# Value products between the first expert stage and the queries, and a rebuilt prologue, in a two-layer fused block

### What does this kernel compute?

```python
x = x + tanh(g_xattn[0]) * L0_xattn(layernorm(x), ctx, lens)   # the prologue
x = x + tanh(g_ffn[0])   * L0_ffn(layernorm(x))                # 8 gated experts, top 2
x = x + tanh(g_xattn[1]) * L1_xattn(layernorm(x), ctx)         # cross attention, 16 heads
x = x + tanh(g_ffn[1])   * L1_ffn(layernorm(x))                # latent attention, 8 experts

# L0_xattn: a projection of the normed tokens plus a decayed copy of one context row per token
h = rmsnorm(embeds, g_res) @ W_in.T + b_in
h_patch = rmsnorm(patch_embeds, g_init)            # decayed scan, then gathered by cumsum(lens)
# L0_ffn: every expert is computed for every token and weighted
top_vals, top_idx = top_k(x @ Wg + bg, 2);  w = softmax(top_vals)
y[e] = ((x @ W0[e] + b0) * silu(x @ W1[e] + b1)) @ W2[e] + b2
# L1_xattn: the keys and values come from the context alone, not from x
q = x @ Wq;  k, v = split(ctx @ Wkv)
out = layernorm(softmax(q k^T) v @ Wout)
```

### What does the change do?

The context's weights come as two chunks of key columns ahead of the first experts and two chunks of value columns behind them. The value products go between the last products of the expert stage and the queries, one of their quarters among these last products, one cut in two around the layer norm's turning. The routing weights are computed beside the first expert, the two of them by a tanh of half the difference of the two best logits. The raw buffers get two more places, lent by split buffers that are not yet in use. In the prologue the small vectors are loaded as rows on one or a few partitions and turned or spread by TensorE, the order on ScalarE and VectorE is another, and the first layer norm's inverse root is computed on VectorE by two Newton steps. Later chunks move in the orders of GpSimd and ScalarE.

```diff
     RAW, SPLIT = 4, 8
+    LENT = 2
-    KV, FFN0, Q, OUT, FFN1 = 0, KC, KC + 3 * E, KC + 3 * E + 1, KC + 3 * E + 2
+    HALVES = KC // 2
+    KEYS, FFN0, VALUES = 0, HALVES, HALVES + 3 * E
+    Q, OUT, FFN1 = VALUES + HALVES, VALUES + HALVES + 1, VALUES + HALVES + 2
...
     def on_vector(self, i):
-        if i < self.FFN0:
-            return i in (1, 3)
-        if i < self.Q:
+        if i < self.FFN0 + 3:
+            return i in (self.FFN0, self.FFN0 + 1)
+        if i < self.VALUES:
             return (i - self.FFN0) % 3 == 2
-        return i in (self.OUT, self.FFN1 + 1)
+        return i == self.OUT
...
+    def inverse_roots(self, dve, out, var, eps, tmp):
...
+        for step in self.STEPS:
+            link([dve.scalar_tensor_tensor(out=t[b], in0=y[b], scalar=minus_half[b], in1=y[b], op0=ALU.mult, op1=ALU.mult) for b in both][-1])
+            link([dve.scalar_tensor_tensor(out=y[b], in0=t[b], scalar=step, in1=y[b], op0=ALU.add, op1=ALU.mult) for b in both][-1])
...
     def load_rows(self, act):
-        act.dma_start(self.ginit[:, :], A["L0_xattn_g_init"][0:D].partition_broadcast(P)).then_inc(self.s_rows, 16)
-        act.dma_start(self.bin_row[:, :], A["L0_xattn_b_in"].partition_broadcast(P)).then_inc(self.s_rows, 16)
...
+        act.dma_start(self.rows[0:1, 0, :], row(A["L0_xattn_g_init"][0:D])).then_inc(self.s_rows, 16)
+        act.dma_start(self.rows[0:1, 1, :], row(A["L0_xattn_b_in"])).then_inc(self.s_rows, 16)
...
         def _(pe):
+            dp.turn_columns(pe)
             dp.sum_lengths(pe)
...
-            S.keep_clock(pe, 3, 2)
             dp.turn_weights(pe)
-            S.keep_clock(pe, 3, 2)
-            dp.turn_tokens(pe)
-            S.keep_clock(pe, 3, 2)
+            dp.spread_rows(pe)
+            S.keep_clock(pe, 7, 4)
             kv.keys(pe, 0, low=False)
             dp.products(pe)
...
             pe.wait_ge(n0.s_lo, 1)
             gate0.logits(pe)
-            for q in range(2):
-                kv.values(pe, q)
-            gate0.turn_weights(pe)
-            for q in range(2, 4):
-                kv.values(pe, q)
-            gate0.biases(pe, kv_used=KC)
             for n in range(N0 + LAG):
-                if n < 2:
-                    pe.wait_ge(kv.s_vlo, 3 + n)
+                if n == 1:
+                    pe.wait_ge(gate0.s_sub, 1)
+                    pe.wait_ge(biases.s_cols, 2)
                 if n < N0:
                     ffn0.up(pe, n)
+                if n == N0:
+                    kv.values(pe, 0)
+                if n == LAG:
+                    pe.wait_ge(kv.s_klo, 1)
+                if n == 4:
+                    pe.wait_ge(kv.s_klo, 4)
                 if n >= LAG:
                     ffn0.down(pe, n - LAG)
-            S.keep_clock(pe, 0, 16)
+                if n == 6:
+                    gate0.turn_weights(pe)
+                if n == 8:
+                    gate0.biases(pe)
+            kv.values(pe, 1)
+            pe.wait_ge(ffn0.s_y, NT * (E - 1))
+            kv.values(pe, 2, 0)
             nx.turn(pe)
-            S.keep_clock(pe, 0, 5)
+            kv.values(pe, 2, 1)
+            kv.values(pe, 3)
             cross.queries(pe)
+            pe.wait_ge(kv.s_vlo, 4)
             cross.null_scores(pe, 0)
...
         def _(pool):
...
-            W.low(pool, REST)
+            pool.wait_ge(nx.s_lo, 1)
+            for i in range(REST, REST + 3):
+                W.low(pool, i)
             for b in range(NT):
                 cross.null_values(pool, b)
+            W.low(pool, REST + 3)
...
-            for i in range(REST + 1, Stream.N):
-                if not W.on_vector(i):
-                    W.low(pool, i)
+            pool.wait_ge(n2.s_lo, 1)
+            for i in range(REST + 4, Stream.N):
+                W.low(pool, i)
...
         def _(dve):
...
+                if n < 4:
+                    kv.keys_low(dve, n)
+                if n in (0, 1):
+                    gate0.choose(dve, n)
                 if n == 1:
+                    gate0.differ(dve)
+                if n == 4:
+                    gate0.two_weights(dve)
```

More of the change, by code:

```diff
@@ L118, in link @@
         self.chain.link(ins)
+    GUESS = 0x5f376908
+    STEPS = 1.50087896, 1.50000057
+    def inverse_roots(self, dve, out, var, eps, tmp):
+        both, link = range(NT), self.link
+        t = [tmp[:, b, 0:1] for b in both]
+        minus_half = [tmp[:, b, 1:2] for b in both]
+        y = [out[:, b:b + 1] for b in both]
+        for b in both:
+            dve.tensor_scalar(minus_half[b], var[:, b, :], eps, -0.5, ALU.add, ALU.mult)
+        link([dve.tensor_scalar(t[b], var[:, b, :], eps, None, ALU.add) for b in both][-1])
+        link([dve.tensor_scalar(y[b].bitcast(I32), t[b].bitcast(I32), -0.5, float(self.GUESS), ALU.mult, ALU.add) for b in both][-1])
+        for step in self.STEPS:
+            link([dve.scalar_tensor_tensor(out=t[b], in0=y[b], scalar=minus_half[b], in1=y[b], op0=ALU.mult, op1=ALU.mult) for b in both][-1])
+            link([dve.scalar_tensor_tensor(out=y[b], in0=t[b], scalar=step, in1=y[b], op0=ALU.add, op1=ALU.mult) for b in both][-1])
     def want_table(self, act, func):
@@ L141, in __init__ @@
         rows = lambda m: m.rearrange("(k p) c -> p k c", p=P)
-        self.sources = [[rows(A["L1_xattn_Wkv"][k * P:(k + 1) * P, :])] for k in range(KC)]
+        context = lambda i, at: [rows(A["L1_xattn_Wkv"][2 * i * P:2 * (i + 1) * P, at:at + INNER])]
+        self.sources = [context(i, 0) for i in range(self.HALVES)]
         for e in range(E):
             self.sources += [[rows(A[n][e])] for n in ("L0_ffn_W1", "L0_ffn_W0", "L0_ffn_W2")]
+        self.sources += [context(i, INNER) for i in range(self.HALVES)]
         self.sources += [[rows(A["L1_xattn_Wq"])], [rows(A["L1_xattn_Wout"])]]
@@ L202 @@
 class Depool:
-    WINB, IDXB, ZB, OUTB = 4, 5, 6, 7
-    CONSTS = 10
+    WINB, IDXB, ZB, OUTB = 0, 1, 2, 3
+    CONSTS = 11
+    LENGTHS, COLUMNS, HOT, STEP, DIFF = 1, 2, 3, 4, 5
+    LEN, RES = 0, NT
     def __init__(self, S, c, A):
@@ L210, in __init__ @@
         self.ctx = c.sb("ctx", [P, NT, CTX])
-        self.lens = c.sb("lens", [P, NT], I32)
-        self.lensf = c.sb("lensf", [P, NT])
+        self.lens = c.sb("lens", [NT, P], I32)
+        self.lensf = c.sb("lensf", [NT, P])
+        self.gres = c.sb("gres", [KD, P])
+        self.graw = c.sb("graw", [1, 4])
+        self.rows = c.sb("rows", [1, 2, D])
+        self.cols = c.sb("cols", [P, NT + KD])
         self.bidx = c.sb("bidx", [P, 3, NT])
@@ L238, in __init__ @@
         self.cg = c.sb("cg", [P, NT, D])
[L239 to L243, removed]
+        (self.s_len, self.s_win, self.s_ctx, self.s_rows, self.s_index, self.s_counted, self.s_decay, self.s_wT,
+         self.s_wTs, self.s_ssq, self.s_z, self.s_zt, self.s_ztc, self.s_pick, self.s_out, self.s_var, self.s_root) = (
+            c.sem(n) for n in ("len", "win", "ctx", "rows", "index", "counted", "decay", "wT", "wTs", "ssq", "z", "zt",
+                               "ztc", "pick", "out", "var", "root"))
     def load(self, sp):
         A, S = self.A, self.S
-        for b in range(NT):
-            sp.dma_start(self.lens[:, b:b + 1], A["mask_BxS2_if0"][b].rearrange("(p a) -> p a", a=1)).then_inc(self.s_len, 16)
         sp.dma_start(S.x[:, :, :], A["x"].rearrange("b p d -> p b d")).then_inc(S.s_x, 16)
@@ L303, in mean_squares, with root, turn_columns, spread_rows @@
         dve.tensor_scalar(self.rctx[:, :], self.ssq[:, :], 1.0 / CTX, RMS_EPS, ALU.mult, ALU.add).then_inc(self.s_var, 1)
[L305 to L308, removed]
+    def root(self, act, i):
+        t = (self.rstd, self.rctx)[i]
+        act.wait_ge(self.s_var, i + 1)
+        act.activation(t[:, :], t[:, :], ACT.Sqrt).then_inc(self.s_root, 1)
+    def turn_columns(self, pe):
+        S = self.S
+        pe.wait_ge(self.s_len, 32)
+        pe.wait_ge(self.s_index, self.LENGTHS)
+        out = S.ps[:, self.ZB, :]
+        pe.transpose(out[:, self.LEN:self.LEN + NT], self.lensf[:, :], S.ident[0:NT, 0:NT])
+        pe.transpose(out[:, self.RES:self.RES + KD], self.gres[:, :], S.ident[0:KD, 0:KD]).then_inc(self.s_counted, 1)
+    def spread_rows(self, pe):
+        S = self.S
+        pe.wait_ge(self.s_rows, 64)
+        pe.matmul(S.ps[:, self.OUTB, 0:4], S.ones_row[:, :], self.graw[:, :], start=True, stop=True).then_inc(self.s_counted, 1)
+        pe.wait_ge(self.s_index, self.DIFF)
+        pe.matmul(S.ps[:, self.IDXB, :], S.ones_row[:, :], self.rows[:, :, :].rearrange("a r d -> a (r d)"),
+                  start=True, stop=True).then_inc(self.s_counted, 1)
     def turn_weights(self, pe):
@@ L474, in context_low, with keys @@
                           ALU.subtract).then_inc(self.s_clo, 1)
-    def keys(self, pe, k, low):
+    def keys(self, pe, i, low):
         if low:
-            self.stream.ready(pe, Stream.KV + k)
+            self.stream.ready(pe, Stream.KEYS + i)
         else:
-            if k == 0:
+            if i == 0:
```

(63 more changed lines are left out.)

262 lines of the change are left out of this document (138 added, 124 removed).

### What does the profiler show before the change?

The page is one execution under the profiler, slowest core; times in us unless marked ns, Lnnn a source line. Parts: engine busy times, 40 slices in busy tenths (PEclk is TensorE's granted clock), DMA queues, the critical chain, the costliest instruction groups (busy, mean ns, idle before and its releaser), DMA issues. The chain is left out here.

```text
span 315.0 us, 6550 instructions; the slowest of 8 cores (307.5 to 315.0 us)
## 1 busy us (share of the span) xinstructions
PE 271.9 (86%) x2670; PEld 221.6 (70%) x2678; DVE 194.7 (62%) x360; ACT 186.7 (59%) x317; POOL 157.5 (50%) x168
## 2 busy tenths in 40 slices
PE   0568860999999999999999998979998888999994
PEld 0347730488888878888888884767765566888883
DVE  0579529377386589564647576597575882574442
ACT  1446169259788566858585856458524292954551
POOL 3037137509989999696968557024395000140000
PEclk9989995799999999999999999999999955999999
DMA  2896979342987762958475666300000000000000
GB/s 64 274 276 135 231 216 326 119 159 113 334 270 255 233 243 34 367 157 246 160 244 177 228 208 193 135 5 2 2 0 2 0 2 2 3 0 3 0 2 33
DMA packets 25878, 42.92 MB, mean 136 GB/s; under 512 B 3012, under 2 KB 18680, under 8 KB 25336
## 3 DMA queue, kind: packets, MB, share of 16 engines
q1 hardware_dynamic: 24840, 42.11, 42.3%
q10 hardware_dynamic: 1008, 0.40, 0.5%
HBM read 42.24 MB, written 0.26 MB: 135 GB/s over the span
## 5 line engine op out<-in xcount | busy, mean ns | idle before, releaser
L188 POOL TENSOR_TENSOR g_ws_split<-g_ws_raw,g_ws_split 128x512 bf16<-128x512 f32 x104 | 129.7, 1281 | 97.6 <-ACT g_ws_split L181 97.6
L777 PE MATMUL banks<-g_sh_zt,g_ws_split 128*128 128x256 bf16 x960 | 112.6, 273 | 1.0 <-DVE g_e_hg L835 1.0
L777 PEld LDWEIGHTS banks<-g_sh_zt,g_ws_split 128*128 128x128 bf16 x960 | 93.6, 98 | 13.1 <-DVE g_e_hg L835 1.9
L181 ACT ACTIVATE g_ws_split<-g_ws_raw 128x1024 bf16<-128x1024 f32 x76 | 76.1, 1054 | 14.6 <-DMA g_ws_raw<-in_L_ffn_W 8.9
L794 PE MATMUL banks<-g_ws_split,g_e_hg 128*128 128x256 bf16 x576 | 70.2, 273 | 0.6 <-DVE g_e_hg L835 0.6
L794 PEld LDWEIGHTS banks<-g_ws_split,g_e_hg 128*128 128x128 bf16 x576 | 56.2, 98 | 7.6 <-issue 0.7
L835 DVE TENSOR_TENSOR g_e_hg<-banks,g_e_hg 128x512 bf16<-128x512 f32 x48 | 33.1, 689 | 36.2 <-ACT g_e_hg L819 36.1
L829 DVE SCALAR_TENSOR_TENSOR banks<-banks,g_eb_col,g_e_acted 128x256 f32<-128x256 f32 x64 | 28.2, 486 | 24.6 <-PE banks L777 24.6
L813 ACT ACTIVATE g_e_acted<-banks,g_eb_col 128x256 f32<-128x256 f32 x64 | 26.9, 472 | 20.3 <-PE banks L777 20.2
L819 ACT ACTIVATE g_e_hg<-banks 128x512 bf16<-128x512 f32 x48 | 28.6, 596 | 14.7 <-DVE banks L829 14.2
L188 DVE TENSOR_TENSOR g_ws_split<-g_ws_raw,g_ws_split 128x2048 bf16<-128x2048 f32 x12 | 29.1, 2423 | 1.2 <-ACT g_ws_split L181 1.1
(11 more groups left out here) (241 smaller groups left out, 298.6 us busy)
## 6 DMA issues: line engine op xcount, KB each, us to landing
g_ws_raw<-in_L_ffn_W SPq DMA_DIRECT2D x24, 1024.0 KB, 6.6
g_ws_raw<-in_L_ffn_w SPq DMA_DIRECT2D x16, 512.0 KB, 4.4
g_ws_raw<-in_L_xattn_Wkv SPq DMA_DIRECT2D x4, 1024.0 KB, 18.0
g_ws_raw<-in_L_xattn_Wq SPq DMA_DIRECT2D x1, 1024.0 KB, 4.9
g_ws_raw<-in_L_xattn_Wout SPq DMA_DIRECT2D x1, 1024.0 KB, 5.4
dp_ctx<-in_ctx SPq DMA_DIRECT2D x1, 512.0 KB, 9.7
g_sh_x<-in_x SPq DMA_DIRECT2D x1, 256.0 KB, 7.8
dp_win<-in_L_xattn_W_in SPq DMA_DIRECT2D x1, 256.0 KB, 12.2
```

Source lines behind the costliest of these rows:

```text
L181: act.activation(self.split[:, i % self.SPLIT, 0, cols], self.raw[:, i % self.RAW, cols], ACT.Copy).then_inc(self.s_high, 1)
L188: last = eng.tensor_tensor(self.split[:, i % self.SPLIT, 1, cols], self.raw[:, i % self.RAW, cols], self.split[:, i % self.SPLIT, 0, cols] ...
L777: mm = pe.matmul(self.S.ps[:, bank, i * T:(i + 1) * T], self.in_weights(which, wp)[:, k, m * P:m * P + P], self.S.zt[:, ap, k, :], start=( ...
```

### What were the times without the change?

| | |
|---|---|
| time, median of 3 runs | 316.57 us (315.91 to 323.56) |
| the profiled execution, its own time | 316.99 us |
| its span, slowest core (all cores) | 315.0 us (307.5 to 315.0) |
| TensorE busy, granted clock | 271.9 us (86%), 0.956 |
| VectorE, ScalarE, GpSimd busy | 194.7, 186.7, 157.5 us |
| read from memory | 42.24 MB, 135 GB/s over the span |
| granted clock, 50 to 60 us and 80 to 190 us | 0.58 and 1.00 |
| TensorE busy, 50 to 60 us and 80 to 190 us | 4.25 of 10 and 108.82 of 110 us |

### Faster or slower?

Change in run time: -4.0%.

The changed kernel takes 303.98 us (median of 4 runs, 303.45 to 304.59) where the kernel before takes 316.24 us (315.45 to 323.56): a ratio of 0.9601, 95% interval 0.9567 to 0.9636. The ratio is formed from the fast executions alone and is therefore not the quotient of the two medians: in some executions, of any kernel, the cores of a die show a lower granted clock and take longer. The profiled execution took 304.59 us; its slowest core spans 302.9 us, the others 299.0 to 302.4 (before: 307.5 to 315.0).

The account below looks back on a forecast made before the run. TensorE, held up by small work, was taken to set the time in the stretch changed. 316.6 - 24.6 (earlier experts) + 2.5 (first expert) + 4.8 (value products) = 299.3 us, 8 times in 10 between 293 and 307 us.

Parts of the forecast that it names:

- The start of the experts: Prologue: without value products and routing wait in front, the first expert product starts near 39 us instead of 63.6, gaining 24.6 us.
- TensorE's wait of 10.90 us between the halves of the value products: Before the first expert: TensorE stands still 10.90 us for routing weights that VectorE works out; the change removes this wait.
- the 2.5 us allowed for the first experts: First expert: router operations and key splits beside it, and less head start for the second expert's weights, give back 2.5 us.
- The value products behind the experts: Before the queries: 11.6 us of value products return, 6.8 us hidden in place of filler, about 4.8 us lengthening the path.
- The way to the other side: Expert stage: GpSimd's splits can't keep up, it ends at 191.2 us as before, kernel takes 323 us; slower given 0.04.

### Why was the prediction nearly right?

Forecast 299.3 us, within 293 to 307; measured 303.98 us, ratio 0.9601 (0.9567 to 0.9636). The direction and the mechanism were right, and one term of the sum was much too small. That the total came as near as 4.7 us is in part luck: the gain at the start was 4.8 us larger than forecast, which covers most of the 7.0 us by which that term was short.

**The main cause.** The kernel is faster because the first expert no longer waits for the value products and for the routing weights: its first product starts at 34.2 us instead of 63.6 on the slowest core. With only the value weights and products put back in front, the kernel took 314.05 us; with only the router's choice and the wait for it put back, 313.52 us; with both, 318.04 us, 0.9997 (0.9962 to 1.0031) of the kernel before. So each alone on the path loses three quarters of the gain (9.1 and 9.3 of 12.6 us by the ratios), since either one covers most of the other. The rest of the change was worth nothing in time without the two, but that kernel had a wait of 4.65 us of its own, from the place of the tanh on ScalarE, so a worth of a few us isn't excluded. What the rebuilt prologue and the two lent buffers are worth once the two have moved was not run by itself.

**The start of the experts** was put at 39 us, a gain of 24.6 us, with the logits where they were. They ended 5.3 us earlier (34.4 against 39.7), and the gain of this step was 29.4 us. Most of that seems to come with the value weights, which no longer load and split beside the prologue: over all cores the logits ended at 38.4 to 43.1 us before, at 31.3 to 33.9 after, and with the value weights and products alone put back at 36.4 to 39.5. TensorE's wait of 10.90 us between the halves of the value products was read as VectorE's routing arithmetic; the trace shows that the logits ended at 39.7 us and were only taken up at 47.43, because ScalarE had waited 8.04 us for an expert chunk. The step held all the same, since the change takes both away.

**The step that failed is the 2.5 us allowed for the first experts.** The prediction put the router's operations and the key splits "beside the first expert" at 2.5 us, an allowance without a sum behind it; the stage of the experts took 139.7 us, of which 2.6 are value products, against 127.6: 9.5 us. In the first 16 us of that stage VectorE was busy 13.5 us and TensorE only 11.2. With the choice of the two experts left out, the stage fell to 135.7 to 136.5 us on six of the eight cores and the kernel took 301.71 us, so the choice is some 3 us of it. Visible in the trace beside it: 2.2 us of waiting for a weight split on VectorE, 1.6 us of slower products behind a gap, and about 1.3 us of the router's turns and biases that now lie in the stage; these were not run by themselves. The early start has a large part in it: with the value products back in front, where the first expert began 13 to 20 us later and the choice still ran beside it, TensorE waited for no weight split and the stage took 131.2 us, 3.6 us over the kernel before. So some 6 of the 9.5 us belong to the weight splits and the router's operations falling together right behind the logits, and not to the router's operations as such.

Small operations on VectorE are dear there because of GpSimd. With the choice in front of the experts, an operation on two tensors of 128x16 took 0.87 to 1.12 us while GpSimd was splitting weights and 0.17 to 0.18 us after it had stopped; reductions took 0.17 throughout. In the changed kernel six of the eight operations of the choice on two tensors took 0.87 to 1.08 us beside GpSimd's splits, and two 0.21 and 0.24; with the value products back in front, where GpSimd idled during the first half of the choice, that half took 0.16 to 0.18 us an operation beside the same first expert (slowest core). The trace of the kernel before shows the same step, from 1.07 to 0.17 us, when GpSimd's splits end at 53.28 us, so the price of the choice beside GpSimd could have been read ahead of the run. The Trainium skill ("SBUF — State Buffer", section "Who interferes with whom") says that a VectorE instruction with two inputs in SBUF contends with a GpSimd instruction that reads SBUF, while one with at most one such input, outside the two-port modes, does not. The trace agrees with it in both halves.

**The value products behind the experts** were forecast to lengthen the path by 4.8 us. They cost 2.6 us among the last expert products, and the stretch before the queries grew by 1.2 us, 3.8 us: near. The forecast took their length, 11.6 us, from a place where part of them ran at a granted clock of 0.70 (56.1 to 60 us); at the new place they took 10.8 us. Against the kernel with the value products put back, where the stretch before the queries took 5.4 us, their price is 5.2 us.

**Missing from the sum: the cross attention**, whose stretch from the queries to the output projection is 3.0 us longer (28.7 against 25.6). GpSimd's splits now lie beside VectorE's maxima of the scores there. With GpSimd's old order this stretch was 25.6 us again and the kernel took 304.08 us, no less: the splits moved into the latent attention, and TensorE's wait for the maxima there rose from 1.8 to 3.3 us. So the loss goes with the splits wherever they stand in the attention; that it would go away with fewer splits left at that point was not run.

**The way to the other side** (GpSimd's splits fall behind without the head start, so that the kernel takes 323 us) did not come: none of TensorE's waits in the stage of experts that the changed kernel's profile names, on any core, is for GpSimd.

### What carries over to other kernels?

Products that depend on nothing recent, as keys and values of a fixed context do, are worth moving to where the critical engine runs filler; here 10.8 us of them cost 3.8 to 5.2 us at the new place. When two things stand side by side in front of a stage, moving one can gain little (here some 3 of 12.6 us): judge them together, and undo them one by one and together to see it. Work moved "beside" a stage is paid in the queue of the engine that takes it: add up that engine's busy time in the first microseconds of the stage, at the durations that its operations have while the neighbour engine is busy.

### What did the runs show that was not expected?

An operation of VectorE on a few numbers cost mostly five to six times as much beside GpSimd's splits: 0.87 to 1.12 us instead of 0.17 (128x16, two tensor inputs), and a Newton pair of 128x1 took 1.78 and 1.15 us instead of 0.35 and 0.23. Putting the splits of three chunks elsewhere did not change the time of the kernel, it changed which stage paid. And two small loads that slipped behind two more big chunks in the same queue delayed TensorE by 9.54 us.
